# Unused TensorE products at the start, the score mask on VectorE, and new orders of the units on every engine

### Which function is being tuned?

```python
xn = layernorm(x)
q, k, v = xn @ Wq.T, xn @ Wk.T, xn @ Wv.T
q, k = rope(rms_norm(q, qn_w)), rope(rms_norm(k, kn_w)); q = q * 128 ** -0.5
scores = where((dist >= 0) & (dist <= 64), q @ k.T, finfo(float32).min)
s = (softmax(scores) @ v) @ Wo.T
thought = layer_norm(xn, in_gamma, in_beta)[:, -1] @ agg_w + agg_b
for _ in range(4):
    t = gelu(layer_norm(thought, pn_gamma, pn_beta) @ d1_w + d1_b)
    thought = thought + (t @ d2_w + d2_b)
broadcast = thought @ bc_w + bc_b
g = silu(layer_norm(xn + sigmoid(xn @ gate_w + gate_b) * broadcast, out_gamma, out_beta))
out = x + s * g
```

### What does the change do?

- TensorE begins with five units `warm` of two products each of a tile of ones with itself; nothing reads what they write.
- mean:0, which waits for the load of colv, stands behind K:1 instead of ahead of xT:1. VectorE makes xn:2 ahead of the network's first centering. rep:1 and rep:2 are gone: a DMA that repeats the four rows writes all 128 partitions, and ScalarE halves them in place.
- The mask is added to the scores by VectorE (`msk`), in PSUM, ahead of the maxima.
- For agg_w and bc_w VectorE makes one weighted sum of the two halves of the weights (`two_rows`), and TensorE only sums it over the partitions.
- d2_w is loaded ahead of Wq 2 and 3. The orders of all engines, the banks and the slots are new: some copies, scalings and normalisations go to another engine (VectorE had 7 pTe, 3 cTe and 4 norm, and has 4, 4 and 1).

```diff
 PE_ORDER = units("""
-    rep:0 rep:2 mean:0 xT:1 var:0 rep:1 xT:2 K:1 K:2 Q:0 xT:0 Q:4 V:1 aggm:0 V:2 mean:1 Q:1 var:1 K:0 d1:0 kT:2 Q:6
-    d1T:0 Q:3 T:1 Q:7 G:1 d2:0 Q:2 d2T:0 Q:5 mean:2 G:2 var:2 T:4 T:6 kT:1 T:3 T:0 kT:0 S:6 d1:1 S:3 d1T:1 T:5 S:4
-    T:2 S:1 S:5 X:6 d2:1 S:2 T:7 d2T:1 C:6 X:4 mean:3 S:0 var:3 X:5 C:4 X:2 S:7 d1:2 C:2 d1T:2 O:4 X:3 X:7 X:1 d2:2
-    C:1 d2T:2 C:3 mean:4 C:7 var:4 O:6 d1:3 O:7 d1T:3 X:0 C:5 d2:3 C:0 d2T:3 O:5 bc:0 O:0 O:2 O:1 O:3
+    warm:0 warm:1 rep:0 warm:2 xT:1 warm:3 warm:4 xT:2 K:1 mean:0 K:2 var:0 Q:0 Q:4 V:2 xT:0 Q:1 aggm:0 V:1 mean:1
+    Q:5 var:1 T:4 K:0 d1:0 Q:2 d1T:0 Q:6 Q:3 d2:0 Q:7 d2T:0 G:2 kT:0 mean:2 T:0 kT:2 var:2 G:1 T:1 kT:1 T:2 d1:1 S:4
+    d1T:1 S:2 T:3 d2:1 S:3 d2T:1 T:7 S:1 T:5 mean:3 T:6 S:7 var:3 S:0 X:4 S:6 d1:2 X:2 C:4 d1T:2 X:1 S:5 O:4 X:3
+    d2:2 X:6 C:1 C:3 d2T:2 C:6 X:0 mean:4 C:2 var:4 O:6 X:7 d1:3 C:7 d1T:3 X:5 C:0 O:7 d2:3 C:5 d2T:3 O:0 bc:0 O:2
+    O:5 O:1 O:3
 """)
 DVE_ORDER = units("""
-    stats:1 wplus:0 identb:0 stats:2 xn:1 cen:0 xn:2 fve:0 ft:0 stats:0 xn:0 tab:0 tab:2 krot:2 xTe:0 krot:1 tab:1
-    kcos:1 qrot:0 qrot:4 kadd:1 qcos:4 agg:0 qcos:0 qadd:4 qadd:0 cen:1 kcos:2 fve:1 kadd:2 ft:1 qrot:1 ve:0 qcos:1
-    krot:0 qadd:1 kcos:0 kadd:0 zz:0 qrot:6 qcos:6 qTe:1 qadd:6 qmul:6 qrot:3 gbias:1 qcos:3 qadd:3 qmul:3 th:0
-    cen:2 gbias:2 fve:2 qrot:5 qrot:2 qcos:5 ft:2 kTe:0 qadd:5 qcos:2 mx:6 qadd:2 qrot:7 mx:3 zz:1 qTe:5 qcos:7 mx:4
-    rinv:6 qTe:2 mx:1 qadd:7 mx:5 pTe:6 rinv:4 norm:4 mx:2 th:1 rinv:5 cTe:6 cen:3 pTe:4 rinv:2 fve:3 norm:2 pTe:5
-    ft:3 rinv:1 mx:0 pTe:2 rinv:3 mx:7 cTe:4 rinv:0 norm:0 cTe:2 zz:2 rinv:7 norm:7 pTe:3 pTe:1 th:2 cen:4 fve:4
-    ft:4 zz:3 pTe:0 th:3 thB:0 hb:0 gu:1 gu:2 gy:2 gst:2 gst:1 gz:2 gz:1 gg:2 so:2 gg:1 so:1 fin:1
+    stats:1 wplus:0 xn:1 stats:2 xn:2 cen:0 tab:1 fve:0 tab:0 ft:0 stats:0 krot:1 krot:2 kcos:1 kcos:2 xn:0 kadd:1
+    kadd:2 aggv:0 qrot:4 qrot:0 qcos:4 agg:0 qcos:0 qrot:1 qadd:4 qcos:1 cen:1 qadd:1 fve:1 qmul:1 qTe:4 ft:1 qrot:5
+    qadd:0 qcos:5 tab:2 qadd:5 krot:0 qmul:5 zz:0 kcos:0 qrot:2 kadd:0 qcos:2 qadd:2 qmul:2 th:0 gbias:2 cen:2
+    qrot:3 fve:2 qcos:3 gbias:1 ft:2 qrot:7 qadd:3 qcos:7 qrot:6 qadd:7 zz:1 qcos:6 msk:4 msk:2 mx:4 mx:2 qadd:6
+    msk:3 th:1 qTe:7 msk:1 rinv:4 cen:3 mx:1 fve:3 rinv:2 msk:7 mx:3 ft:3 mx:7 msk:6 rinv:1 qTe:5 mx:6 rinv:3 msk:0
+    zz:2 cTe:4 pTe:1 mx:0 msk:5 rinv:6 mx:5 pTe:3 pTe:6 rinv:0 cTe:1 cTe:3 th:2 rinv:5 cTe:6 cen:4 rinv:7 norm:7
+    fve:4 ft:4 zz:3 pTe:5 th:3 bcv:0 hb:0 gu:1 gu:2 gy:2 gst:2 gst:1 gz:2 gz:1 gg:2 so:2 gg:1 so:1 fin:1
 """)
 POOL_ORDER = units("""
-    lrs:1 lrs:2 root:0 lrs:0 kr:1 kr:2 rq:0 rq:4 kmul:1 qmul:4 qmul:0 root:1 kmul:2 rq:1 kr:0 qmul:1 kmul:0 rq:6
-    rq:3 rq:7 rq:2 rq:5 root:2 qmul:5 qmul:2 norm:6 qmul:7 norm:5 root:3 norm:1 norm:3 root:4 gy:1 grs:2 grs:1 fin:2
+    lrs:1 lrs:2 root:0 kr:1 kr:2 lrs:0 rq:0 rq:4 kmul:2 kmul:1 rq:1 qmul:4 root:1 rq:5 qmul:0 kr:0 rq:2 kmul:0 rq:6
+    rq:3 rq:7 root:2 qmul:3 qmul:7 qmul:6 norm:4 root:3 norm:2 norm:1 norm:3 norm:6 norm:0 norm:5 root:4 gy:1 grs:2
+    grs:1 fin:2
...
-        rep:0 xT:1 xT:2 K:2 kT:2 Q:7 S:2 X:2 C:2 X:3
+        rep:0 xT:1 xT:2 K:2 T:0 kT:1 T:7 S:0
...
-            sp.dma_start(xt[0:64, 0], x[0, 64:128]).then_inc(l_x[0], 16)
             sp.dma_start(Wq[:, 0], wq[:, 0]).then_inc(l_wq[0], 16)
             sp.dma_start(rope_s[:, :, 1:], rope[:, :, 1:]).then_inc(l_rope, 16)
+            sp.dma_start(xt[0:64, 0], x[0, 64:128]).then_inc(l_x[0], 16)
...
+            sp.dma_start(d2_s[:, :, :], d2w).then_inc(l_d2, 16)
+            sp.dma_start(maskt[:, :, :, :], masks).then_inc(l_mask, 16)
             sp.dma_start(Wq[:, 2], wq[:, 2]).then_inc(l_wq[2], 16)
-            sp.dma_start(maskt[:, :, :, :], masks).then_inc(l_mask, 16)
             sp.dma_start(Wq[:, 3], wq[:, 3]).then_inc(l_wq[3], 16)
-            sp.dma_start(d2_s[:, :, :], d2w).then_inc(l_d2, 16)
             sp.dma_start(Wg[:, :, :], gw).then_inc(l_wg, 16)
             sp.dma_start(bc_s[:, :, :], bcw).then_inc(l_bc, 16)
+            sp.dma_start(rows_s[:, :, :], rows.unsqueeze(0).to_broadcast([128, 4, D])).then_inc(l_rows, 16)
...
+            def warm():
+                eng.wait_ge(p_init, 1)
+                for half in range(2):
+                    last = nc.tensor.matmul(net_turned[:, 128 * half:128 * half + 128], ones[:, :], ones[:, :], start=True, stop=True)
+                last.then_inc(pe["warm"], 1)
...
             def scores(s):
-                after_dve(eng, "identb", 0)
-                eng.wait_ge(l_mask, 16)
...
-                nc.tensor.matmul(bank[:, :].rearrange("p (u b c) -> p u b c", u=2, b=2), identb[:, :],
-                                 maskt[:, n - 1].unsqueeze(2).to_broadcast([128, 2, 2, 128]), start=True, stop=False)
                 for u in range(2):
                     for b in range(2):
                         c = 2 * u + b
                         last = nc.tensor.matmul(bank[:, 128 * c:128 * c + 128].rearrange("p (a c) -> p a c", a=2),
-                                                qT[:, s, 128 * c:128 * c + 128], windows[u], start=False, stop=(c == 3))
+                                                qT[:, s, 128 * c:128 * c + 128], windows[u], start=True, stop=True)
                 last.then_inc(pe["S"], 1)
...
             def net_agg():
-                after_dve(eng, "ft", 0)
-                eng.wait_ge(l_agg, 16)
+                after_dve(eng, "aggv", 0)
                 for m in range(DC):
-                    for c in range(DC):
-                        last = nc.tensor.matmul(NET[:, 2 * DC + m:2 * DC + m + 1], agg_s[:, c, 128 * m:128 * m + 128], ft[:, c, 0:1],
-                                                start=(c == 0), stop=(c == DC - 1))
+                    last = nc.tensor.matmul(net_agg_out[:, m:m + 1], sums[:, 128 * m:128 * m + 128], ones[:, 0:1], start=True,
+                                            stop=True)
                 last.then_inc(pe["aggm"], 1)
...
             def net_broadcast():
-                after_dve(eng, "thB", 0)
-                eng.wait_ge(l_bc, 16)
-                for c in range(DC):
-                    last = nc.tensor.matmul(net_row, thB[:, c, :], bc_s[:, c, :], start=(c == 0), stop=(c == DC - 1))
-                last.then_inc(pe["bc"], 1)
+                after_dve(eng, "bcv", 0)
+                nc.tensor.matmul(net_row, ones[:, :], sums[:, :], start=True, stop=True).then_inc(pe["bc"], 1)
 
...
-            def rows_out(i):
-                after_pe(eng, "rep", i)
-                src = bank_of("rep", i)[:, :].rearrange("p (k d) -> p k d", k=2)
-                nc.scalar.activation(rows_s[:, 2 * i - 2:2 * i], src, ACT.Identity, scale=0.5).then_inc(ac["rows"], 1)
+            def halve_rows():
+                eng.wait_ge(l_rows, 16)
+                nc.scalar.activation(rows_s[:, :, :], rows_s[:, :, :], ACT.Identity, scale=0.5).then_inc(ac["rows"], 1)
...
-            eng.dma_start(rows_in[:, :], rows.rearrange("(o a) d -> o (a d)", o=1)).then_inc(l_rows, 16)
...
+            def masked(s):
+                after_pe(eng, "S", s)
+                eng.wait_ge(l_mask, 16)
+                four = bank_of("S", s)[:, :].rearrange("p (u b c) -> p u b c", u=2, b=2)
+                nc.vector.tensor_tensor(four, four, maskt[:, tile_of(s) - 1].unsqueeze(2).to_broadcast([128, 2, 2, 128]),
+                                        ALU.add).then_inc(dv["msk"], 1)
+
             def maxima(s):
-                after_pe(eng, "S", s)
+                after_dve(eng, "msk", s)
                 nc.vector.tensor_reduce(nb[:, s, :], bank_of("S", s)[:, :].rearrange("p (c n) -> p c n", c=4), AX.X,
...
+            def two_rows(w, f):
+                link(nc.vector.tensor_scalar(sums[:, :], w[:, 0], f[:, 0:1], None, ALU.mult))
+                return nc.vector.scalar_tensor_tensor(out=sums[:, :], in0=w[:, 1], scalar=f[:, 1:2], in1=sums[:, :],
+                                                      op0=ALU.mult, op1=ALU.add)
+            def aggregate():
+                after_dve(eng, "ft", 0)
+                eng.wait_ge(l_agg, 16)
+                two_rows(agg_s, f0).then_inc(dv["aggv"], 1)
 
...
-                if kind == "thB":
+                if kind == "bcv":
                     after_dve(eng, "th", K_STEPS - 1)
-                    nc.vector.tensor_copy(thB[:, :, :], th[:, K_STEPS, :].unsqueeze(2).to_broadcast([128, DC, 128]))\
-                        .then_inc(dv["thB"], 1)
+                    eng.wait_ge(l_bc, 16)
+                    after_pe(eng, "aggm", 0)
+                    two_rows(bc_s, th[:, K_STEPS, :]).then_inc(dv["bcv"], 1)
```

More of the change, by code:

```diff
@@ L54 @@
+    Q:5 var:1 T:4 K:0 d1:0 Q:2 d1T:0 Q:6 Q:3 d2:0 Q:7 d2T:0 G:2 kT:0 mean:2 T:0 kT:2 var:2 G:1 T:1 kT:1 T:2 d1:1 S:4
+    d1T:1 S:2 T:3 d2:1 S:3 d2T:1 T:7 S:1 T:5 mean:3 T:6 S:7 var:3 S:0 X:4 S:6 d1:2 X:2 C:4 d1T:2 X:1 S:5 O:4 X:3
+    d2:2 X:6 C:1 C:3 d2T:2 C:6 X:0 mean:4 C:2 var:4 O:6 X:7 d1:3 C:7 d1T:3 X:5 C:0 O:7 d2:3 C:5 d2T:3 O:0 bc:0 O:2
```

(116 more changed lines are left out.)

### What did one profiled run look like?

One profiled execution on the slowest core, in us unless ns is written; L12 is line 12 of the kernel. 1 busy time (PEld: TensorE's weight loads), 2 busy tenths in 40 slices (PEclk: granted clock), 3 DMA queues, 4 the chain that ended last, 5 costly groups with the idle time before them and its releaser, 6 DMA issues.

```text
span 97.2 us, 1626 instructions; the slowest of 8 cores (94.5 to 97.2 us)
## 1 busy us (share of the span) xinstructions
PE 87.1 (90%) x496; PEld 57.7 (59%) x496; DVE 61.1 (63%) x151; ACT 48.1 (49%) x193; POOL 36.6 (38%) x62
## 2 busy tenths in 40 slices
PE   1832999999998799999999999999999999999960
PEld 1202444344642445455978979996868776878840
DVE  0440561058999999973899996999653203219780
ACT  0520140575225659836857999999944034120110
POOL 2330230455966958844725160465000200003630
PEclk9999999999999999999999999999999999999998
DMA  2879999999999810000000000000000000000003
GB/s 62 187 180 346 300 271 337 386 224 319 291 343 324 250 56 0 0 0 0 0 0 10 0 0 0 0 0 3 7 0 0 0 0 7 0 0 0 0 3 108
DMA packets 4061, 9.76 MB, mean 100 GB/s; under 512 B 594, under 2 KB 1811, under 8 KB 3796
## 3 DMA queue, kind: packets, MB, share of 16 engines
q1 hardware_dynamic: 3760, 9.57, 32.3%
q10 hardware_dynamic: 292, 0.08, 0.5%
HBM read 8.99 MB, written 0.26 MB: 95 GB/s over the span
## 4 chain that ended last, share of the span: by engine, by line
PE 77%; DMA 7%; POOL 5%; DVE 2%; issue 2%; ACTq 1%; ACT 1%; POOLq 0%; DVEq 0%
PE bank L393 15%; PE bank L530 15%; PE bank L519 8%; PE bank L494 7%; DMA colv<-cols 7%; PE bank L414 6%; PE net L568 4%; PE net L578 4%; PE bank L474 4%; PE bank L502 4%; PE bank L489 2%; POOL t L759 2%; PE bank L445 2%; PE net L585 2%; PE bank L463 1%
## 5 line engine op out<-in xcount | busy, mean ns | idle before, releaser
L651 ACT ACTIVATE junk<-bank 128x128 bf16<-128x128 f32 (+1 forms) x44 | 11.5, 276 | 11.7 <-PE bank L393 6.7
L393 PE MATMUL bank<-Wq,xT 128*128 128x512 f32 x32 | 15.4, 604 | 0.0
L530 PE MATMUL bank<-Wo,cT 128*128 128x256 f32 x64 | 14.9, 383 | 0.0
L530 PEld LDWEIGHTS bank<-Wo,cT 128*128 128x128 f32 x64 | 11.8, 190 | 2.2 <-ACT cT L659 0.8
L667 ACT ACTIVATE prob<-bank,nb 128x128 f32<-128x128 f32 x32 | 11.3, 421 | 0.0
L651 ACT ACTIVATION_READ_ACCUMULATOR junk<-bank 128x1 f32 (+1 forms) x44 | 9.1, 206 | 0.0
L779 POOL TENSOR_TENSOR frs<-fve,neghalf 128x1 f32<-128x1 f32 x5 | 3.2, 630 | 15.3 <-DVE fve L907 15.3
L494 PEld LDWEIGHTS bank<-kTb,qT 128*128 128x128 f32 x64 | 8.4, 192 | 0.2
L494 PE MATMUL bank<-kTb,qT 128*128 128x128 f32 x64 | 8.4, 275 | 0.0
L393 PEld LDWEIGHTS bank<-Wq,xT 128*128 128x128 f32 x32 | 5.5, 190 | 4.9 <-issue 4.7
L732 POOL TENSOR_TENSOR rq<-sse,neghalf 128x4 f32<-128x4 f32 x8 | 8.1, 1015 | 0.6
(11 more groups left out here) (115 smaller groups left out, 167.0 us busy)
## 6 DMA issues: line engine op xcount, KB each, us to landing
Wq<-wq SPq DMA_DIRECT2D x4, 512.0 KB, 11.1
Wo<-wo SPq DMA_DIRECT2D x4, 512.0 KB, 20.2
d_s<-d1w SPq DMA_DIRECT2D x1, 1024.0 KB, 12.1
d_s<-d2w SPq DMA_DIRECT2D x1, 1024.0 KB, 18.1
Wk<-wk SPq DMA_DIRECT2D x2, 256.0 KB, 5.7
Wv<-wv SPq DMA_DIRECT2D x1, 512.0 KB, 8.3
Vb<-Va SPq DMA_DIRECT2D x3, 128.0 KB, 10.0
xt<-x SPq DMA_DIRECT2D x2, 128.0 KB, 2.4
```

The lines of the kernel that those rows point to most:

```text
L393: last = nc.tensor.matmul(dst, xT[:, n, c, :], w[:, c, :], start=(c == 0), stop=(c == DC - 1))
L530: last = nc.tensor.matmul(projected(n), cT[:, slot(CT_SLOTS, s), 128 * h:128 * h + 128], Wo[:, G * j + h, :], start=(s == first_of(n) and ...
L651: last = nc.scalar.activation(junk[rows_, at % 2, 128 * h:128 * h + 128], bank_of(of, i)[rows_, 128 * h:128 * h + 128], ACT.Square, accum_ ...
```

### How fast was the old version?

| | before |
|---|---|
| time, median of 3 runs | 98.32 us (97.94 to 98.43) |
| the profiled execution's own time | 99.01 us |
| its span on the slowest core | 97.2 us (cores: 94.5 to 97.2) |
| PE busy | 87.1 us (90%), 496 matmuls |
| DVE busy | 61.1 us (63%) |
| ACT busy | 48.1 us (49%) |
| POOL busy | 36.6 us (38%) |
| one DVE operation on 128x512 float32 | 0.68 to 0.69 us |
| DMA | 9.76 MB, its 16 engines busy in the first 34 us |

### What was expected?

TensorE was taken to bound the kernel: 98.3 us, less 10.3 us from an earlier start and a shorter run of products, plus 1.5 us given back to waits, gives about 89.5 us, between 86 and 93 us.

### Faster or slower?

The edit saved 6.0% of the run time.

The changed kernel takes 92.34 us (median of 4 runs, 92.28 to 92.54) against 98.38 us: ratio 0.940, 95% interval 0.937 to 0.943, 6.0 us faster. 89.5 us had been forecast, in a range of 86 to 93 us.

A forecast was written before the change was run, and what follows sets the result against it.

The forecast's parts named there:

- the way to end slower that the forecast did name: Masks and new copies put all eight steps behind VectorE and ScalarE, breaking up TensorE's products: about 100 us; slower given 0.04.
- TensorE bounds the kernel, so a sooner start pays: From first key product at 13.28 us to last projection near 94 us TensorE hardly idles; starting sooner wins time.
- The keys near 8 us: At the start, K:1 in the new order can begin near 8 us instead of 13.28 us.
- 5.3 us by the keys' start: At the start, keys freed from mean:0's wait for colv and a 2.07 us rep product: 5.3 us won.
- another 1.5 us by the unused products: Ahead of the half-paced keys, unused products save about 1.5 of 2 to 3 us, since TensorE falls idle again.
- The mask's products gone, 2.0 us: On TensorE's chain, the mask's products, 2% of it, go: 2.0 us won; VectorE takes on 5.5 us of masks.
- 1.5 us given back for TensorE waiting "at times" on VectorE and ScalarE: VectorE and ScalarE, nearly full between 55 and 70 us, and late rope tables make TensorE wait: 1.5 us lost.
- 1.5 us for the network's first and last products and an idle time: On TensorE, the products of agg, half of bc and one short idle time go: 1.5 us won.

### Why was the prediction right, and which terms of it were off?

The main cause of the 6.0 us: the key and query products start 4.7 us sooner (first query product at 16.86 us before and 12.16 us after, median of the cores; 19.01 and 13.77 us on the slowest), and the new orders keep the products going behind that start. Put into the kernel before alone, the new start took 95.55 us against 98.38 us; the changed kernel takes 92.34 us. The mask's move to VectorE contributes next to nothing at full clock.

**What the forecast owes to luck.** The forecast has no term for the granted clock. In a later set of runs of the very same kernel 18 of 32 cores fell to 0.81 and it took 103.85 us, 5% slower than the kernel before; the range of 86 to 93 us holds only for runs at full clock, and the way to end slower that the forecast did name is another one.

**TensorE bounds the kernel, so a sooner start pays: right, but not by itself.** The forecast took the sooner start at full worth. With the start alone only 2.8 us came through, as TensorE then waited 1.3 us for the history's normalised tokens and 1.3 us for the network's input: from the first query product to the last projection it took 77.2 us on every core, against 74.9 us before. The changed kernel puts the second query product and one values' product ahead of the history's transpose, and takes 73.0 us for that stretch on the slowest core; its waits there are 0.2 and 0 us (up to 1.2 us at the transpose on the cores that start earliest). The sum had no term for the new orders as a gain, and they and the rest of the change are worth the other 3.2 us.

**The keys near 8 us, once the network's product and the two products that spread the rows are out of their way: right.** They start at 8.75 us on the slowest core, 7.93 us in the median, against 11.95 us. Before, TensorE waited 1.5 us in the median for the network's columns (3.4 us on the slowest core, not at all on one), and the product that spreads two of the rows took 2.07 us. With the network's mean and variance ahead of the keys again they started at 9.75 us in the median. Of these 1.8 us the wait for the columns is 0 to 1.1 us, core by core; the rest is the work that stood ahead of the keys.

**5.3 us by the keys' start and another 1.5 us by the unused products, 6.8 us in all: too much.** It was 5.2 us on the slowest cores and 4.7 us in the median. On the slowest cores 0.8 us is missing because the keys start at 8.75 us and not at 8 us. The row that the 5.3 us were read from is also an outlier: that core began its keys at 13.28 us, the seven others at 11.35 to 12.09 us. Another 0.8 us is missing from the 1.5 us: from first key to first query product it was 5.7 us on that core and is 5.0 us. Nor did all eight key products run at half pace before: on that core the first six took 0.85 us each and the rest 0.43 us. The last unused products also hold back the second transpose (it stands at 8.32 us, its input was there at 7.90 us). And keys that start 4 us sooner find a slower TensorE: in the kernel before with the new start but no unused products it took 6.0 us from first key to first query product, with them 4.6 us, and 4.9 us in the kernel before itself (medians). So without them the first query product came 1.3 us later and the kernel took 96.70 us instead of 95.55 us (on two chips; by the ratios to the kernel before on each, 0.8 us). They pay, by about 1 us. The Trainium skill (TensorE: Matmul & The Clock Gate, Part 1: The HAM clock gate) says that the array runs at 1.2 GHz by default and at 2.4 GHz once it has been busy; by that rule, products that nobody reads are a way to buy the doubling, and the trace agrees with the factor: early key products stand 0.85 us apart and late ones 0.43 us, though the granted clock in the rows shows 1.00 for both.

**The mask's products gone, 2.0 us, and 1.5 us given back for TensorE waiting "at times" on VectorE and ScalarE: right as a sum, for a reason that goes further than was said.** With the mask back on TensorE the score stage (from d1:1 to X:3 in TensorE's list) took 18.75 us instead of 18.26 us, and the cores at full clock had spans of 89.55 us in the median against 89.4 us. The stage changed its bound: VectorE was busy for 18.18 of 18.26 us, and with the mask on TensorE that engine for 18.75 of 18.75 us. That holds at full clock alone: on cores at 0.81 TensorE stays busy throughout either way, and the stage took 20.72 us with the mask on VectorE and 22.47 us with it on TensorE. (The lists give ScalarE five more copies, not three; ScalarE was busy for 15.19 of the 18.26 us.) In the old orders the same move cost 3.7 us (99.27 against 95.55 us); that comes near the prediction's strongest way to end slower, about 100 us with all steps behind VectorE and ScalarE. What avoids it here must lie in the copies and normalisations that left VectorE and in the new order of the rest; which of them does was not tried.

**1.5 us for the network's first and last products and an idle time: too much.** Between first query product and last projection the former take 0.50 us instead of 0.95 us and the latter 0.59 us instead of 1.03 us, and TensorE's idle time is 0.7 us instead of 0.9 us: 1.0 us together. The middle in all went from 74.9 to 73.0 us, 1.9 us where 2.0 us had been forecast, but by two misses that cancel: 0.5 us less from these terms, and 0.4 us more from the mask's move and the new orders together (0.9 us, where the sum had 2.0 less 1.5).

**Left out of the sum: the tail.** Before, the last 32 projections ended the kernel and VectorE followed 0.9 us later. Now VectorE's chain from the network's broadcast through the last normalisation is the longer one and ends 1.5 us behind the products, on every core: 0.5 us lost. **And the base:** the profiled execution before was one of 99.01 us, 0.6 us above the median, so 6.7 us between the spans are 6.0 us between the medians. Start -1.6, middle -0.1, tail -0.5, base -0.6 us make up the difference between the 8.8 us forecast and the 6.0 us measured.

What stays open: how the 3.2 us divide among the new orders, banks and slots, the moved copies, the two-row sums and the order of the loads was not tried, and the time of the changed kernel without the unused products is known at full clock from two cores only (spans of 90.7 and 91.5 us, against 89.0 to 90.5 us).

### What carries over to other kernels?

Before work is moved off the bounding engine, look at the busy time of the receiver in the same stretch: here 13.56 of 15 us left no room, and 2 us of TensorE against 5.4 us of VectorE was worth nothing with reordering (at full clock) and cost 3.7 us without. An earlier start is only worth what the next units in the order can follow; read the waits after moving it and reorder there. And compare all cores before a start time is taken from the slowest one.

### What did the hardware show that had not been expected?

At full clock on all cores the changed kernel takes 92.3 us; in a later set of runs it took 103.9 us, because the granted clock fell to 0.81 at 17 to 18 us on some cores and stayed there to the end, while the kernel before, in turns with it on the same chip, stayed at 0.99 to 1.0 on every core of 13 runs and took 98.5 us. Three variants of the changed kernel (without the unused products, with the network's mean ahead of the keys, with the mask on TensorE) had a mean clock of 0.84 to 0.85 on nearly all cores of another chip (104.5 to 105.2 us), where the kernel before again kept its clock. The changed kernel itself was not run there, and the chip of its 92.3 us is not on record, so whether the chip or the hour decides between 92.3 and 103.9 us stays open. The kernel does matter: in these later sets every one of the 23 runs of the changed kernel and its three variants lost the clock on some cores. In the first two of these variants, whose query products start 2.0 and 2.4 us later, the clock fell about 2 us later too, at 19 to 21 us. Beside them, the three kernels that keep the old orders lost it on one pair of cores in 1 of 4 runs (new start alone), in 0 of 4 (new start without the unused products) and in 2 of 10 (new start with the mask on VectorE). So the gain of 6% can turn into a loss of 5%, and what tips it is not settled: from 15 to 21 us, around the fall, the products are packed alike on a core that falls (2.97 and 2.84 us busy in two stretches of 3 us) and on one that does not (2.77 and 3.00 us), and the kernel with only the new start, though it too begins at once, mostly keeps it.

The Trainium skill (TensorE: Matmul & The Clock Gate, Seeing it yourself) describes a peak-current limit that takes a die to 13/16 of the clock once a third core of that die runs dense products. 13/16 is 0.8125, and the rows' 0.81 agree. The runs differ in the extent: in the profiled execution of 103.63 us cores 0 and 1 and cores 4 and 5 fell (means of 0.84 to 0.85), while cores 2 and 3, and 6 and 7, of the same two dies stayed at 0.995 to 1.0, and in all other runs too the cores with a mean clock under 0.9 come in these pairs, from one pair to all four. They also differ in the condition: the kernel before, with TensorE busy for 90% of the span on its slowest core, kept 0.99 to 1.0 on all eight cores in all of its 20 runs beside the experiments.
